# Attention head on one Trainium2 core: a second PSUM bank for the first keys, a later token split, and block 1's q rotated on VectorE

**Trace summary.** One profiled execution on the slowest core, in us unless ns is written; L12 is line 12 of the kernel. 1 busy time (PEld: TensorE's weight loads), 2 busy tenths in 40 slices (PEclk: granted clock), 3 DMA queues, 4 the chain that ended last, 5 costly groups with the idle time before them and its releaser, 6 DMA issues.

```text
span 1081.4 us, 19776 instructions
## 1 busy us (share of the span) xinstructions
PE 1037.9 (96%) x7120; PEld 852.8 (79%) x7120; DVE 770.8 (71%) x1146; ACT 637.2 (59%) x1303; POOL 443.8 (41%) x544
## 2 busy tenths in 40 slices
PE   6899999999999977999999999999999999999995
PEld 3677777777777754887888888888888888887884
DVE  6678888888888874866676767777666777674573
ACT  4466666666666554325667666666756666664353
POOL 2678888788888730000222222222222222311271
PEclk9899999999999996999999999999999999999998
DMA  5111111111111014448899999999999999985552
GB/s 187 39 36 32 42 33 32 34 51 32 42 32 32 23 38 136 137 146 277 221 267 258 260 266 261 251 260 275 252 275 240 279 261 263 259 231 132 165 197 87
DMA packets 120981, 171.36 MB, mean 158 GB/s; under 512 B 10114, under 2 KB 63746, under 8 KB 120804
## 3 DMA queue, kind: packets, MB, share of 16 engines
q1 hardware_dynamic: 111856, 149.54, 43.4%
q0 software_dynamic: 8736, 20.45, 11.6%
q10 hardware_dynamic: 292, 0.10, 0.0%
HBM read 151.45 MB, written 23.07 MB: 161 GB/s over the span
## 4 chain that ended last, share of the span: by engine, by line
PE 58%; DVE 1%; ACT 1%; issue 0%; DMA 0%; POOL 0%; ACTq 0%; POOLq 0%; DVEq 0%
PE up_ps L1407 4%; PE up_ps L1408 4%; PE up_ps L1406 4%; PE gate_ps L1406 4%; PE gate_ps L1407 4%; PE gate_ps L1408 4%; PE down_ps L1433 3%; PE down_ps L1432 3%; PE down_ps L1431 3%; PE e_up_ps L1457 3%; PE e_up_ps L1458 2%; PE e_up_ps L1459 2%; PE e_gate_ps L1466 2%; PE e_up_ps L1468 2%; PE e_up_ps L1466 2%; PE e_up_ps L1467 2%
## 5 line engine op out<-in xcount | busy, mean ns | idle before, releaser
L950 POOL DMA_INDIRECT sum_dram<-rows,target_i x39 | 62.7, 1608 | 365.2 <-ACT rows L1050 365.2
L1278 DVE TENSOR_TENSOR e_lo<-e_raw,e_hi 128x1408 fp32r<-128x1408 f32 x78 | 126.5, 1623 | 48.2 <-ACT e_hi L1024 48.2
L1024 ACT CAST e_hi<-e_raw 128x1408 fp32r<-128x1408 f32 x78 | 107.5, 1380 | 54.5 <-PE e_up_ps L1468 54.5
L317 ACT ACTIVATE prob<-score_ps,nbias 128x256 f32<-128x256 f32 (+1 forms) x256 | 117.8, 470 | 3.2 <-DVE nbias L439 3.2
L257 POOL TENSOR_TENSOR probT<-probT,masks 128x256 f32<-128x256 f32 x128 | 91.6, 742 | 58.9 <-DVE probT L469 58.9
L1283 DVE TENSOR_TENSOR ed_lo<-ed_raw,ed_hi 128x1024 fp32r<-128x1024 f32 x39 | 47.8, 1225 | 71.7 <-ACT ed_hi L1032 71.5
L956 POOL DMA_INDIRECT rows<-x_dram,token_i x39 | 52.8, 1353 | 100.0 <-DVE target_i L1247 70.7
L439 DVE TENSOR_REDUCE nbias<-score_ps 128x2 f32<-128x512 f32 (+1 forms) x128 | 86.3, 674 | 4.4
L324 ACT COPY probT<-probT_ps 128x512 f32<-128x512 f32 x64 | 37.6, 587 | 87.5 <-PE probT_ps L579 87.5
L545 PE MATMUL proj_ps<-wqkv_lo,xT_hi 128*128 128x512 f32 x180 | 79.3, 441 | 0.0
L547 PE MATMUL proj_ps<-wqkv_hi,xT_lo 128*128 128x512 f32 x180 | 71.9, 400 | 0.0
(11 more groups left out here) (243 smaller groups left out, 2985.3 us busy)
## 6 DMA issues: line engine op xcount, KB each, us to landing
e_raw<-in_We_gu SPq DMA_DIRECT2D x78, 704.0 KB, 6.2
ed_raw<-in_We_down SPq DMA_DIRECT2D x39, 512.0 KB, 5.3
raw_ring<-in_Ws_gu SPq DMA_DIRECT2D x58, 256.0 KB, 6.2
wd_raw<-in_Ws_down SPq DMA_DIRECT2D x44, 256.0 KB, 6.8
gu_raw<-in_Ws_gu SPq DMA_DIRECT2D x30, 256.0 KB, 6.1
ed_raw<-in_We_down SPq DMA_DIRECT2D x39, 192.0 KB, 6.7
xT_in<-in_xT SPq DMA_DIRECT2D x16, 256.0 KB, 2.8
x_in<-in_x SPq DMA_DIRECT2D x16, 256.0 KB, 3.2
```

The lines of the kernel that those rows point to most:

```text
L317: nc.scalar.activation(prob[:, g % 2, h, seen], score_ps[:, h, seen], ACT.Exp, bias=nbias[:, s % 2, head:head + 1], scale=1.0, accum_out=r ...
L1024: nc.scalar.copy(e_hi[:, half * HK:(half + 1) * HK, :], raw_half(i, half)).then_inc(e_hi_made, 1)
L1278: nc.vector.tensor_tensor(e_lo[:, part, :], raw_half(i, half), e_hi[:, part, :].bitcast(FP32), ALU.subtract).then_inc(e_lo_made, 1)
```

**Old kernel.**

- median of 3 runs: 1082.62 us (1080.42 to 1084.39)
- profiled execution: its time, its span: 1083.18 us, 1081.4 us
- busy share of the span: PE, DVE, ACT, POOL: 96%, 71%, 59%, 41%
- mean granted TensorE clock: 0.98
- 0 to 28 us: PE busy, DVE busy, granted clock: 16.48 us, 17.44 us, 0.95
- 40 to 52 us: PE busy, POOL busy, granted clock: 8.40 us, 11.13 us, 0.88
- 64 to 80 us: PE busy, granted clock: 16.00 us, 1.00

**Reference program.**

```python
# x: (1, 2048, 512), NH = 16 heads of HD = 32, all float32
qkv = x @ Wqkv
q, k, v = jnp.split(qkv, 3, axis=-1)
q = rmsnorm(q, q_norm_w); k = rmsnorm(k, k_norm_w)   # over 512
q = rope(q, cos, sin);    k = rope(k, cos, sin)      # per head
mask = (q_idx >= k_idx) & (q_idx - k_idx <= 255)
probs = softmax(where(mask, q @ k.T / sqrt(HD), -inf))
x = layernorm(x + (probs @ v) @ Wo)
# then: router, top 2 of 8 experts, one shared expert
x = layernorm(x + ffn(x))
```

**Patch.** Five things change, all in the first steps. The keys of block 0 are turned into the second bank `probT_ps[1]`, and TensorE no longer waits for the low part of q of block 0 before it turns them. ScalarE splits block 1's tokens after it has taken block 0's turned q, where it did so ahead of the trigonometric factors of q; VectorE's half of that split keeps its place. GpSimd takes the first difference of the values after k of block 0 has been rotated. VectorE rotates q of block 1, between its work on group 1 of block 0 and the weighing of k of block 1, with `res` and `oT` as temporaries; GpSimd still scales the factors. GpSimd rotates q from block 2 on, and k from block 1 on.

```diff
--- before.py
+++ after.py
@@ -120,6 +120,10 @@
         oT_ps, proj_ps = bank("oT_ps"), bank("proj_ps")
         turned_ps = probT_ps[0]
 
+        def keys_ps(a):
+
+            return turned_ps if a else probT_ps[1]
+
         w_loaded = [sem(f"w_loaded_{part}") for part in ("q0", "q1", "k0", "k1", "v0", "v1", "o")]
         ident_loaded, const_loaded, masks_loaded = map(sem, ("ident_loaded", "const_loaded", "masks_loaded"))
         x_loaded, xT_loaded, cs_loaded = sem("x_loaded"), sem("xT_loaded"), [sem(f"cs_loaded{i}") for i in range(2)]
@@ -259,6 +263,8 @@
             def v_difference(s):
 
                 wait(pool, v_made, s + 1)
+                if s == 0:
+                    wait(pool, k_rot, 1)
                 wait(pool, pv_mm, 4 * (s - 1))
                 nc.gpsimd.tensor_tensor(v_step[:, s % 2, :], v_ring[:, s % RING, :], v_ring[:, (s - 2) % RING, :], ALU.subtract).then_inc(v_step_made, 1)
 
@@ -275,6 +281,7 @@
                     rms_of(a, 0, q_sq, q_var, q_rms)
                     if a:
                         scale_trig(pool, nc.gpsimd, a, 0, q_rms, q_cs)
+                    if a > 1:
                         wait(pool, k_rot, a)
                         rotate_cos(pool, nc.gpsimd, a, 0, rot_a[:, :], q_cs, q_weighted, q_part)
                         rotate_sin(pool, nc.gpsimd, a, 0, rot_a[:, :], rot_b[:, :], q_part, q_rot)
@@ -345,7 +352,7 @@
             def take_k(a):
 
                 wait(act, kT_mm, a + 1)
-                nc.scalar.copy(kT_hi[:, :, key_slot(a % RING), :], tiled(turned_ps[:, 0, :])).then_inc(kT_hi_made, 1)
+                nc.scalar.copy(kT_hi[:, :, key_slot(a % RING), :], tiled(keys_ps(a)[:, 0, :])).then_inc(kT_hi_made, 1)
 
             def take_v(a):
 
@@ -391,6 +398,8 @@
                     nc.scalar.copy(x1T[:, :, (s - 3) * P:(s - 2) * P], tiled(turned_ps[:, 0, :])).then_inc(x1T_made, 1)
                 if g == 2 and has(a):
                     take_q(a)
+                    if a == 0:
+                        split_xT(1)
                 if g == 3 and has(a):
                     take_k(a)
                 if has(s):
@@ -400,7 +409,6 @@
                 if g == 0 and has(a):
                     square(a, 0, q_weighted, q_sq)
                     if s == -1:
-                        split_xT(1)
                         first_trig(0, q_rms, q_cs)
                 if g == 1 and has(a):
                     wait(act, q_sq, a + 1)
@@ -460,7 +468,7 @@
 
                 wait(dve, kT_hi_made, a + 1)
                 slot = key_slot(a % RING)
-                nc.vector.tensor_tensor(kT_lo[:, :, slot, :], tiled(turned_ps[:, 0, :]), kT_hi[:, :, slot, :].bitcast(FP32), ALU.subtract).then_inc(kT_lo_made, 1)
+                nc.vector.tensor_tensor(kT_lo[:, :, slot, :], tiled(keys_ps(a)[:, 0, :]), kT_hi[:, :, slot, :].bitcast(FP32), ALU.subtract).then_inc(kT_lo_made, 1)
 
             def probT_out(n):
 
@@ -519,6 +527,9 @@
                     if a == 0:
                         rotate_cos(dve, nc.vector, 0, 0, res[:, :], q_cs, q_weighted, q_part)
                         rotate_sin(dve, nc.vector, 0, 0, res[:, :], oT[:, :], q_part, q_rot)
+                if g == 1 and a == 1:
+                    rotate_cos(dve, nc.vector, 1, 0, res[:, :], q_cs, q_weighted, q_part)
+                    rotate_sin(dve, nc.vector, 1, 0, res[:, :], oT[:, :], q_part, q_rot)
                 if g == 1 and has(a):
                     weigh(a, 1, kw_b, k_mm, k_weighted)
                     if a == 0:
@@ -547,9 +558,9 @@
                     last = nc.tensor.matmul(out, l_lo[:, k, :], w_hi[:, k, cols], start=False, stop=(k == KT - 1))
                 return last
 
-            def turned(src):
+            def turned(src, out=turned_ps):
                 for k in range(KT):
-                    last = nc.tensor.transpose(turned_ps[:, 0, k * P:(k + 1) * P], src[:, k * P:(k + 1) * P], ident[:, :])
+                    last = nc.tensor.transpose(out[:, 0, k * P:(k + 1) * P], src[:, k * P:(k + 1) * P], ident[:, :])
                 return last
 
             def scores(s, g):
@@ -603,7 +614,8 @@
                 elif g == 1:
                     wait(pe, rrep_made, min(s, NB))
                 elif g == 2:
-                    wait(pe, qT_lo_made, min(s + 2, NB))
+                    if s >= 0:
+                        wait(pe, qT_lo_made, min(s + 2, NB))
                 else:
                     wait(pe, kT_lo_made, min(s + 2, NB))
 
@@ -672,7 +684,7 @@
                     turned(qk[:, 0, :]).then_inc(qT_mm, 1)
                 if g == 3 and has(a):
                     wait(pe, k_rot, a + 1)
-                    turned(qk[:, 1, :]).then_inc(kT_mm, 1)
+                    turned(qk[:, 1, :], keys_ps(a)).then_inc(kT_mm, 1)
                 if part:
                     project(*part, range(KT) if first else range(KT // 2, KT), first).then_inc(done, 1)
                 if first and g == 1:
```

**Predicted.** TensorE, busy all the time from 64 us on, was taken as the bound, so only its waits in the first 60 us count: 2.7 + 1.4 + 1.9 = 6.0 us, 1082.6 - 6.0 = 1076.6 us, range 1073.0 to 1080.4.

**After the run.** The kernel needs nearly the same time, 0.45% less.

The kernel took 1077.34 us (median of 6 runs, 1076.96 to 1080.02) against 1082.53 us before (6 runs, 1080.42 to 1084.39): 5.2 us less by the medians. The ratio of the two kernels over all these runs is 0.9955, that is 4.9 us, with a 95% interval of 0.9941 to 0.9970. The profiled spans are 1081.4 us before and 1075.8 us after.

A forecast was written before the change was run, and what follows sets the result against it.

The forecast's parts named there:

- a shorter chain ahead of block 0's first scores: Block 0: three delays leave the chain from q's factors over k's rotation to k's turning and split; taken as 2.7 us.
- a shorter wait for block 1's k: Block 1: TensorE idled 3.16 us for k's rotation on GpSimd; with q rotated on VectorE, 1.4 us taken as saved.
- a clock that stays up behind that wait: Block 1: with idle time halved, the clock probably stays up, sparing a slow stretch: 0.7 x 2.7 = 1.9 us.
- the class that was given 0.41: Whole kernel: time within 0.5% of before, chance 0.41; faster by over 0.5% had 0.56, slower 0.03.
- what TensorE saves there to reach the end: From 64 us on TensorE is always busy, so the change is worth what it takes from waits in the first 60 us.
- The sizes by part: Block 0: q's rotation and k's square 1.3 and 0.5 us earlier without ScalarE's split; GpSimd's difference 1.0; q's low part 0.6.
- The second bank: Block 0: turning k no longer waits for q's low part, some 0.6 us.
- The doubt named in the forecast: Block 0: VectorE's other splits may delay k's low part, and GpSimd's difference may stretch one; no separate size.
- the later weighing of k: Block 1: k's weighing comes about 1.8 us later, and the v projection waits about 1.6 us for its square.
- an earlier end of GpSimd's rotation: Block 1: relieved of q's rotation, GpSimd can end k about 1.4 us earlier.
- The full cost: Block 1: the slow stretch of some 6 us behind TensorE's wait cost about 2.7 us.

**Why the forecast held, and where its terms were off.**

The forecast was 1076.6 us within 1073.0 to 1080.4, from three terms: 2.7 us for a shorter chain ahead of block 0's first scores, 1.4 us for a shorter wait for block 1's k, 1.9 us for a clock that stays up behind that wait. Measured were 1077.34 us, 5.2 less than before by the medians (ratio 0.9955, interval 0.9941 to 0.9970). The larger chance, 0.56, had gone to faster by over 0.5%; the ratio says 0.45%, just inside the class that was given 0.41, and its interval reaches into both. The main cause has two parts. Block 0's first scores come 2.5 us sooner after ScalarE's first square of q (10.16 us against 12.68); with these changes alone the kernel took 0.9968 of the time before (0.9953 to 0.9984). And around block 1 TensorE mostly no longer falls to its low clock (granted 0.50, the 1.2 GHz level) behind a 3.16 us wait; with the rotation of q on VectorE alone the kernel took 0.9979 (0.9965 to 0.9994). That the sum came so close is in part luck: the wait was put 1.0 us too high and the clock 0.7 us too low.

**What bounds the first 60 us.** The forecast took what TensorE saves there to reach the end. In this pair of traces it did: from the first scores of group 1 of block 1 on, the rest of the span was 1022.32 us before and 1022.52 us after. TensorE is busy for 319.19 of the 320 us from 60 to 380 us, but near 400 us it waits again, 2.65, 2.87 and 3.52 us. Seven other traces, with the same code in that part, have a rest of 1022.40 to 1024.41 us. With the head changes alone it was 2.1 us longer than before, and 1.56 us of that lie where the last scores at 386 us run at the low clock: their eight transposes took 1.97 us, in the kernel before 1.09. So the saving reaches the end, but the span of a single execution is too noisy to show a part of it.

**The head, 2.7 us forecast, 2.52 measured.** The head is the chain from that first square to block 0's first scores. Its sum was close: 2.52 us in this pair, and 1.5 to 2.9 us over the traces, of which three with the head of before took 12.68, 13.02 and 11.68 us and three with the shorter one 10.16, 10.09 and 10.11. The k rotation ended 7.50 us behind the first square of q, against 9.46. Of this, 0.97 us is that it started earlier, with q's factors no longer behind ScalarE's split of block 1's tokens, though it then waited 0.28 us for its own factors; and 1.0 us is that its first product took 0.69 us in place of 1.69. The other 0.56 us came between that end and the scores (2.66 us against 3.22). Of it the clock of k's turning may be most: in another trace of the head of before the turning ran at full clock (0.66 us against 1.11) and these scores came 2.77 us behind the rotation. The sizes by part were off. With ScalarE's token split put back ahead of q's factors the head grew by 0.7 to 0.8 us; with GpSimd's difference of the values taken early, by 0.5; with k turned into the bank of q again, behind q's low part, by 0.03 to 0.10. The second bank had been put at 0.6 us and is worth next to nothing in this order: k's low part waits for VectorE's half of the token split, 1.44 us beside GpSimd, not for its high part, which is ready 0.55 us sooner. The doubt named in the forecast, that VectorE's other split would hold k's low part, is what happened. The three add up to some 1.3 us of 2.5. One reason is in the rows: an early difference stretches the rotation by 1.0 us but frees the token split behind it, so 0.5 is left. The rest was not taken apart, and each of the three was read from one trace.

**The difference of the values.** It was moved, its cost only partly taken away. Beside it a rotation product took 1.69 us (0.69 alone), the token split's low part 1.44 us (0.68 alone), the last step of k's rotation 1.71 us (0.69 alone), all with two inputs in SBUF. The low part of q, with one input in PSUM, took 0.68 us although 0.46 of it ran beside GpSimd. The Trainium skill, GPSIMD Engine Reference, Specifications, says that GpSimd shares its SBUF interfaces with VectorE and contends with VectorE instructions that have two SBUF inputs; these four durations agree.

**The wait of block 1, 1.4 us forecast, about 0.4 measured.** This is the term that was mis-sized. The forecast set the later weighing of k against an earlier end of GpSimd's rotation, and both came as said: TensorE waited 1.71 us for k's square ahead of the v projection, and GpSimd ended k's rotation 13.93 us behind the first scores of group 1 of block 0, against 15.33 before, 1.40 us sooner. The step that failed is that this end sets when TensorE goes on. GpSimd was no longer the last: it ended at 44.61 us, and TensorE reached the turning at 45.35 us, held by VectorE's copy of probabilities. 0.94 us more went ahead of the next scores, since k's low part stood behind a split of the output weights that took 1.21 us. Both of these were on VectorE, the engine that had been given the work. TensorE's idle time in this stretch was 3.59 us before (3.16 and 0.43) and 3.20 us after. The same 0.4 us comes out another way: the kernel before with its wait filled by useless transposes, so that its clock stayed up (granted 1.00), took 22.98 us from the first scores of group 1 of block 0 to those of block 1, the kernel after 22.60.

**The clock of block 1, 1.9 us forecast (0.7 x 2.7), 2.57 measured against the same trace.** The stretch of low clock cost 25.55 - 22.98 = 2.57 us: filling the wait with 20 transposes of the identity, with k turned as late as before, gave that back, and the kernel took 0.9981 of the time before (0.9970 to 0.9993). That is as much as the rotation on VectorE gave by itself. The full cost was well read (2.7 us); the chance that the clock would stay up was set at 0.7, and it did in five of the six traces with the rotation on VectorE. In the sixth, with the token split put back, it fell behind the 1.70 us wait for k's square, from about 39.2 to 42.9 us, and block 1 took 23.71 us, 1.1 us more than in the kernel after. What was not seen is that the cost differs between executions: with the head changes alone the same wait of 3.15 us was followed by a low clock that ended 3.8 us later rather than 6.8, and cost 23.90 - 22.98 = 0.92 us. Five of the ten executions of that kernel took 1077.0 to 1078.0 us, no more than the kernel after; whether the clock fell in them is not known, since the trace is of one of the other five.

**Left out: the clock in the head.** The forecast took nothing for it. In the kernel after TensorE ran at 0.50 from about 23 to 30 us, over block 0's first scores and block 1's q projection. From those scores to the ones of group 1 took 6.13 us, against 5.54 before. But that difference of 0.6 us is no cost of the change: the interval was 5.54, 6.43 and 6.22 us in three traces with the head of before, and 6.13 and 5.24 us in two with the shorter head, by how long the clock stayed low. With TensorE kept busy around the turning of block 0's keys it was 3.72 us, so the low clock still costs 1.5 to 2.4 us in the kernel after. The Trainium skill, TensorE: Matmul & The Clock Gate, Part 1, says that the clock is gated to 1.2 GHz after idleness; the granted 0.50 behind TensorE's idle times agrees.

By intervals the two traces differ by 2.52 - 0.59 + 2.95 - 0.20 = 4.7 us, the medians by 5.2. The 0.92 us that the profiled run was ahead at the first square of q is not the change's: the kernel with the q rotation alone, whose code up to there is that of before, showed the same 14.39 us.

**What to carry to other kernels.**

Where TensorE waits a few microseconds and then runs slowly, price the slow stretch apart from the wait: here it was 2.6 us of 3.0 in one pair of traces, and dummy work in the gap showed it with the release of k left where it was. When an elementwise job goes to another engine, list what that engine does until the next wait ends, since the new last releaser is likely to be there. When a contended operation is moved, look at which operation it lies beside afterwards, and undo parts one at a time: a part can be worth nothing in the final order.

**What the runs showed of the hardware that I had not expected.**

Transposes kept TensorE's clock up. With 20 transposes of the identity in the wait the granted clock was 1.00 from 44 to 56 us, where it fell to 0.50 without them; 12 and 16 of them did the same in the head, 1.00 from 20 to 36 us. The Trainium skill, TensorE: Matmul & The Clock Gate, Part 4, says that the full clock does not engage for transposes, which do not count as busy in the same way; for holding a clock that is already up these runs show otherwise, and the measurement decides. Whether transposes alone would raise a low clock was not tried.

The low stretch behind nearly the same wait lasted from about 49.2 to 56.0 us in one execution and from about 46.0 to 49.8 us in another, and a wait of 1.70 us was followed by a low clock in one trace and by none in five others (1.7 us each). One trace does not tell what such a wait costs in low clock: the two with the long wait put it at 2.6 and 0.9 us.

The times of one and the same code follow the clock. Of 27 executions of the kernel before, six took 1079.4 to 1081.0 us, at a mean granted clock of 0.982 or 0.983; one took 1082.59 us at 0.983, and the other 20 took 1082.65 to 1085.10 us at 0.979 to 0.981. So a kernel's median also depends on how many of its executions fall into either group.

The head of before took 12.68, 13.02 and 11.68 us in three traces of the same code, the shorter head 10.16, 10.09 and 10.11 us. In the first, ScalarE's split began when block 1's tokens had landed, 2.65, 2.99 and 2.03 us behind the first square of q, and k's turning took 1.11, 1.12 and 0.66 us; the second does not wait for that landing ahead of q's factors, so the change took away some of the spread as well.
